# Expert shares spread by a DMA broadcast instead of TensorE, and the gate computed one chunk ahead

**Profiler page.** The page is one execution under the profiler, slowest core; times in us unless marked ns, Lnnn a source line. Parts: engine busy times, 40 slices in busy tenths (PEclk is TensorE's granted clock), DMA queues, the critical chain, the costliest instruction groups (busy, mean ns, idle before and its releaser), DMA issues. The chain is left out here.

```text
span 1365.0 us, 16645 instructions
## 1 busy us (share of the span) xinstructions
PE 1203.4 (88%) x5315; PEld 827.3 (61%) x5315; DVE 906.1 (66%) x2392; ACT 650.4 (48%) x1050; POOL 632.7 (46%) x509
## 2 busy tenths in 40 slices
PE   5978889999999957777773799999999999999998
PEld 0312477777787821111112588888888888888886
DVE  7576677767677535667657777777766777777632
ACT  3464655555556505566541543444444444444441
POOL 5698466767777532233323443333434433333321
PEclk9999999999999979899985899999999999999999
DMA  9989488778887668999831222222233332222111
GB/s 348 368 313 316 154 216 153 148 142 146 149 159 138 87 140 257 344 340 328 285 140 63 92 93 93 94 93 93 93 121 105 129 107 92 92 92 85 55 56 48
DMA packets 116224, 217.25 MB, mean 159 GB/s; under 512 B 14650, under 2 KB 19798, under 8 KB 116145
## 3 DMA queue, kind: packets, MB, share of 16 engines
q1 hardware_dynamic: 98224, 173.72, 36.9%
q0 software_dynamic: 17920, 42.61, 17.1%
HBM read 133.69 MB, written 82.62 MB: 158 GB/s over the span
## 5 line engine op out<-in xcount | busy, mean ns | idle before, releaser
L1684 POOL TENSOR_TENSOR hid_low<-work,hid_high 128x512 fp32r<-128x512 f32 (+1 forms) x80 | 107.8, 1348 | 365.6 <-ACT hid_high L1735 365.6
L468 POOL DMA_INDIRECT gsum<-arena,scatter_at x80 | 128.4, 1605 | 86.1 <-issue 85.8
L1986 PE MATMUL bank<-y_high,w_in_high 128*128 128x512 f32 (+1 forms) x400 | 160.0, 400 | 1.4 <-DVE y_low L1835 1.4
L2027 PE MATMUL bank<-w_out_high,hid_high 128*128 128x512 f32 (+1 forms) x395 | 157.6, 399 | 0.7 <-issue 0.7
L1986 PE MATMUL bank<-y_high,w_in_low 128*128 128x512 f32 (+1 forms) x400 | 156.7, 392 | 0.0
L1986 PE MATMUL bank<-y_low,w_in_high 128*128 128x512 f32 (+1 forms) x400 | 156.6, 391 | 0.0
L1486 PE MATMUL bank<-ring,ones 128*1 128x512 f32 (+1 forms) x158 | 85.9, 629 | 47.6 <-DVE ring L1386 47.6
L1282 POOL TENSOR_TENSOR square_sum<-square_sum,z_square 128x512 f32<-128x512 f32 x39 | 59.8, 1534 | 146.3 <-ACT z_square L1314 146.3
L1008 PE MATMUL bank<-w_high,sum_high 128*128 128x512 f32 x320 | 124.8, 390 | 1.1 <-DVE w_low L826 1.1
L1008 PE MATMUL bank<-w_high,sum_low 128*128 128x512 f32 x320 | 125.3, 392 | 0.0
L1008 PE MATMUL bank<-w_low,sum_high 128*128 128x512 f32 x320 | 125.3, 391 | 0.0
(11 more groups left out here) (269 smaller groups left out, 2773.3 us busy)
## 6 DMA issues: line engine op xcount, KB each, us to landing
ring<-in_x SPq DMA_DIRECT2D x55, 1024.0 KB, 9.7
gsum<-zeros SPq DMA_DIRECT2D x20, 1056.0 KB, 12.9
sum_in<-gsum SPq DMA_DIRECT2D x19, 1056.0 KB, 7.7
out<-ring SPq DMA_DIRECT2D x19, 1024.0 KB, 4.3
zbuf<-ring SPq DMA_DIRECT2D x17, 1024.0 KB, 5.4
ring<-zbuf SPq DMA_DIRECT2D x17, 1024.0 KB, 7.6
dst_row<-in_dst SPq DMA_DIRECT2D x39, 128.0 KB, 4.2
ring<-in_x SPq DMA_DIRECT2D x3, 512.0 KB, 3.4
```

The lines of the kernel that those rows point to most:

```text
L468: nc.gpsimd.indirect_dma_start(gsum[:, :], bass.IndirectOffsetOnAxis(ap=scatter_at[:, j % 4, b:b + 1], axis=0), rows_out[:, j % 4, b, :], ...
L1684: nc.gpsimd.tensor_tensor(hid_low[:, s, c, 0:width], product[:, c % 2, 0:width], hid_high[:, s, c, 0:width], ALU.subtract).then_inc(hid_lo ...
L1986: last = nc.tensor.matmul(psum[:, 0:width], w[:, k, c * P:(c + 1) * P], m[:, s, k, 0:width], start=(k == 0 and m is y_high and w is w_in_h ...
L2027: last = nc.tensor.matmul(out_bank[tile % 2][0:n, :], m[:, s, k, at], w[:, k, :], start=(k == SH and m is hid_high), stop=(k == order[-1] ...
```

**Old kernel.**

| | before |
|---|---|
| median of 3 runs | 1368.1 us (1366.57 to 1371.0) |
| profiled execution, its time | 1366.8 us |
| profiled execution, its span | 1365.0 us |
| TensorE busy in the span | 1203.4 us (88%) |
| VectorE busy | 906.1 us (66%) |
| ScalarE busy | 650.4 us (48%) |
| GpSimd busy | 632.7 us (46%) |
| TensorE busy from 880 to 1280 us | 400.0 of 400 us, granted clock 1.00 |

**Task.**

```python
x = x + gnn(layernorm(x), ...)                 # stages before
x1 = layernorm(x)                              # [10000, 512]
logits = x1 @ Wg + bg                          # 8 experts
weights, selected = top_k(logits, 2)
weights = softmax(weights)
comb = einsum('sbk,sbke->sbe', weights, one_hot(selected, 8))   # the shares
h = relu(einsum('sbd,edf->sbef', x1, W1) + b1)                  # 8 x 64 hidden
y = einsum('sbef,efd->sbed', h, W2) + b2
out = einsum('sbe,sbed->sbd', comb, y)
shared = relu(x1 @ Ws1 + bs1) @ Ws2 + bs2
x = x + out + 0.5 * shared
```

**Modification.** The shares go another way. They are evicted unsplit from the transposed tile (`comb_T`, 8 x 512), stored to DRAM (16 KB), and loaded again by two DMAs that broadcast each expert's row to 64 partitions (`share`, 128 x 4 x 512, 1 MB); VectorE multiplies by `share` in SBUF instead of by a PSUM bank. The four spreading matmuls of a group and the tables for them, built in the stage before, are gone. The gate and shared expert of group i + 1 are computed ahead of chunk 3 of group i, and ScalarE's evictions of them stand ahead of relu(3). Chunk 0 goes behind the transposes of the logits, with the two output tiles then between it and the transposes of the shares. The first product goes behind output tile 2; GpSimd's scaling of z waits for the shares' input; ScalarE's layer norm of two tiles goes behind relu(3).

```diff
 SyncE
+        def spread_shares(i, s):
+            width = sum(group_tiles(z, i))
+            sp.wait_ge(comb_ready, i + 1)
+            sp.dma_start(shares[s, :, 0:width], comb_T[:, 0:width]).then_inc(share_saved, 16)
+            wait_unless_first(sp, product_ready, HC * i)
+            sp.wait_ge(share_saved, 16 * i + 16)
+            for e in range(2):
+                sp.dma_start(share[e * HALF:(e + 1) * HALF, :, 0:width],
+                             shares[s].rearrange("(c e) n -> e c n", e=2)[e, :, 0:width].partition_broadcast(HALF)
+                             ).then_inc(share_loaded, 16)
...
                 load_z(i + 3, (r + 1) % 2)
+            spread_shares(i, r % 2)
             if not isinstance(i, int) or i > 0:
                 store(i - 1, (r - 1) % 4)
 GpSimd
+            pool.wait_ge(comb_in_ready, i + 1)
             if next_group(z, i, 2):
                 scale(i + 2, s)
 ScalarE
+        def gate_and_shared(i, s):
+            width = sum(group_tiles(z, i))
             act.wait_ge(gate_done, i + 1)
             nc.scalar.activation(logits_T[:, 0:width], gate_bank[0:NE, 0:width], ACT.Identity, ...
...
+        gate_and_shared(0, 0)
...
             act.wait_ge(comb_transposed, i + 1)
-            nc.scalar.activation(hid_low[0:COMB, s, SH, 0:width], gate_bank[0:COMB, 0:width], ACT.Copy
+            wait_unless_first(act, share_saved, 16 * i)
+            nc.scalar.activation(comb_T[:, 0:width], gate_bank[EXACT:EXACT + NE, 0:width], ACT.Copy
                                  ).then_inc(comb_ready, 1)
+            nc.scalar.activation(hid_low[0:COMB, s, SH, 0:width], gate_bank[0:COMB, 0:width], ACT.Copy)
...
             relu(2)
             hidden_high(1)
             hidden_high(2)
+            if more:
+                gate_and_shared(i + 1, 1 - s)
+            relu(3)
             if next_group(z, i, 2):
                 layernorm(i + 2, (r + 2) % 4, (0, 1))
-            relu(3)
             hidden_high(3)
 VectorE
             def weigh(c):
                 dve.wait_ge(relu_ready, HC * i + c + 1)
-                dve.wait_ge(weights_spread, HC * i + c + 1)
+                dve.wait_ge(share_loaded, 32 * i + 32)
                 wait_unless_first(dve, hid_low_ready, HC * i + c - 1)
                 nc.vector.tensor_tensor(product[:, c % 2, 0:width], relu_out[:, c, 0:width],
-                                        spread_bank[:, 0:width], ALU.mult).then_inc(product_ready, 1)
+                                        share[:, c, 0:width], ALU.mult).then_inc(product_ready, 1)
...
-            weigh(0)
             lows(2)
             if two_more:
                 add_shift(i + 2, later, 0)
                 add_shift(i + 2, later, 1)
             output(i - 1, (r - 1) % 4, 2)
+            weigh(0)
             lows(3)
...
                 shift(i + 2)
+            if more:
+                shared_rest(i + 1, 1 - s)
             weigh(3)
 TensorE
-            pe.wait_ge(y_low_ready, count_of(i, len(tiles)))
-            hidden(i, s, SH, gate_bank, gate_done)
-            expert_chunk(i, s, 0)
...
             last.then_inc(logits_back, 1)
+            expert_chunk(i, s, 0)
             transposes(0, 1)
             output(i - 1, 1 - s, 0)
             output(i - 1, 1 - s, 1)
...
             transposes(2)
             expert_chunk(i, s, 1)
-            spread(i, s, 0)
             output(i - 1, 1 - s, 2)
             transposes(3)
             expert_chunk(i, s, 2)
-            spread(i, s, 1)
             output(i - 1, 1 - s, 3)
-            spread(i, s, 2)
+            if more:
+                gate_and_shared(i + 1, 1 - s)
             expert_chunk(i, s, 3)
-            spread(i, s, 3)
```

More of the change, by code:

```diff
@@ L115, in gnn_moe_kernel @@
     zbuf = nc.dram_tensor("zbuf", [z.NG * z.GN, z.D], F32, kind="Internal").ap()
+    shares = nc.dram_tensor("shares", [2, z.NE, z.GN], F32, kind="Internal").ap()
     with ExitStack() as ctx:
@@ L134, in gnn_moe_kernel @@
         with ExitStack() as scope:
-            experts(nc, scope, z, t, bank, ident, bn2_rows, ring, ew, zbuf, out)
+            experts(nc, scope, z, t, bank, ident, bn2_rows, ring, ew, zbuf, shares, out)
 def scan_and_edges(nc, scope, z, t, bank, ident, node_affine, attn_rows, bn1, bias_rows, ring, gsum):
@@ L1085, in __init__ @@
         self.expert_no = sb("expert_no", [P, z.GT, z.NE])
-        self.pick_expert = sb("pick_expert", [P, z.HC, P], F32R)
 def combine_nodes(nc, scope, z, t, bank, ident, node_affine, attn_rows, bias_rows, bn2_rows, ring, ew, gsum, zbuf):
@@ L1107, in combine_nodes @@
     iota_i = sb("iota_i", [P, GT, NE], I32)
-    pick = [sb(f"pick{k}", [COMB, HC, P]) for k in range(2)]
-    no_weight = sb("no_weight", [P, HC * P])
     g2, b2 = sb("g2", [P, DC]), sb("b2", [P, DC])
@@ L1266, in _ @@
                                 base=-3 * NE, pattern=[[0, 1]], channel_multiplier=1).then_inc(tables, 1)
[L1267 to L1275, removed]
         nc.gpsimd.memset(square_sum[:], 0.0).then_inc(pool_summed, 1)
@@ L1400, in split_low @@
                 dve.wait_ge(e_loaded, 16 * LOADS)
-                dve.wait_ge(tables, 4)
+                dve.wait_ge(tables, 3)
                 nc.vector.tensor_scalar(w_out[:, SH, :], w_out[:, SH, :], w_out_scale[:, 0:1], None, ALU.mult
@@ L1417, in split_low @@
             if i == W_OUT + CH + 1:
-                nc.vector.tensor_scalar(ew.pick_expert[:].rearrange("p c m -> p (c m)"), no_weight[:], 0.0, None,
-                                        ALU.mult)
                 o.then(nc.vector.tensor_copy(ew.expert_no[:], iota_i[:]))
-                o.then(nc.vector.tensor_tensor(ew.pick_expert[0:COMB], pick[0][:], pick[1][:], ALU.add))
         nc.vector.memset(flags[:, :, :, 4:], 0.0)
@@ L1425, in _ @@
         nc.vector.memset(ones2[:], 1.0)
-        nc.vector.memset(no_weight[:], 0.0)
         nc.vector.memset(w_out[:, SH, :], 0.0).then_inc(e_set, 1)
@@ L1537, in in_fours, with experts @@
         step(i, i % 4)
-def experts(nc, scope, z, t, bank, ident, bn2_rows, ring, ew, zbuf, out):
+def experts(nc, scope, z, t, bank, ident, bn2_rows, ring, ew, zbuf, shares, out):
     def sb(name, shape, dt=F32):
@@ L1550, in experts @@
     w_in_high, w_in_low, w_out_high, w_out_low = ew.w_in_high, ew.w_in_low, ew.w_out_high, ew.w_out_low
-    b_hidden, expert_no, pick_expert = ew.b_hidden, ew.expert_no, ew.pick_expert
+    b_hidden, expert_no = ew.b_hidden, ew.expert_no
+    EXACT = COMB
     assert NG % 4 == 0
@@ L1568, in experts @@
     y_high, y_low = sb("y_high", [P, 2, DC, GN], F32R), sb("y_low", [P, 2, DC, GN], F32R)
-    logits_T = sb("logits_T", [NE, GN])
+    of_expert = sb("of_expert", [EXACT + NE, GN])
+    logits_T, comb_T = of_expert[0:NE], of_expert[EXACT:EXACT + NE]
+    share = sb("share", [P, HC, GN])
     top, top_at = sb("top", [P, GT, 8]), sb("top_at", [P, GT, 8], U32)
@@ L1574, in experts @@
     chosen = [sb(f"chosen{k}", [P, GT, NE]) for k in range(2)]
-    comb = sb("comb", [P, GT, NE])
     comb_high = sb("comb_high", [P, GT, NE], F32R)
     comb_in = sb("comb_in", [P, GT, P])
+    comb = comb_in[:, :, EXACT:EXACT + NE]
     shared_relu = sb("shared_relu", [P, GN])
@@ L1594, in experts @@
               "comb_ready"))
-    hidden_done, relu_ready, weights_spread, product_ready, hid_high_ready, hid_low_ready = map(
-        sem, ("hidden_done", "hidden_relu_ready", "weights_spread", "product_ready",
-              "hid_high_ready", "hid_low_ready"))
+    share_saved, share_loaded = sem("share_saved"), sem("share_loaded")
+    hidden_done, relu_ready, product_ready, hid_high_ready, hid_low_ready = map(
+        sem, ("hidden_done", "hidden_relu_ready", "product_ready", "hid_high_ready", "hid_low_ready"))
     out_done, out_ready = sem("out_done"), sem("out_ready")
     t_bank, hid_bank, out_bank = bank[0:2], bank[2:4], bank[4:6]
-    gate_bank, spread_bank = bank[6], bank[7]
+    gate_bank = bank[6]
     logits_rows = gate_bank[:, 0:GT * NE].rearrange("p (t e) -> p t e", t=GT)
@@ L1716, in high @@
                                      ACT.Copy).then_inc(y_high_ready, 1)
+        def gate_and_shared(i, s):
+            width = sum(group_tiles(z, i))
+            act.wait_ge(gate_done, i + 1)
+            nc.scalar.activation(logits_T[:, 0:width], gate_bank[0:NE, 0:width], ACT.Identity,
+                                 bias=b_hidden[0:NE, SH:CH]).then_inc(logits_ready, 1)
+            wait_unless_first(act, shared_low, i)
+            nc.scalar.activation(shared_relu[HALF:P, 0:width], gate_bank[HALF:P, 0:width], ACT.Relu,
+                                 bias=b_hidden[HALF:P, SH:CH]).then_inc(shared_ready, 1)
+            act.wait_ge(shared_ready, i + 1)
+            nc.scalar.activation(hid_low[HALF:P, s, SH, 0:width], shared_relu[HALF:P, 0:width], ACT.Copy)
+            nc.scalar.activation(hid_high[HALF:P, s, SH, 0:width], shared_relu[HALF:P, 0:width], ACT.Copy
+                                 ).then_inc(shared_high, 1)
         layernorm(0, 0, range(GT))
@@ L1736, in hidden_high @@
```

(12 more changed lines are left out.)

**Predicted.** TensorE was taken as the bound, but made to wait for a loop of 31.0 us a group, 0.4 more than before: about 8 us over nineteen groups, plus perhaps 5 us for the first; predicted 1379 us, range 1351 to 1402.

**Outcome.** Run time went up by 2.4%.

The changed kernel took 1403.3 us (median, 1398.97 to 1404.17) against 1369.6 us of the kernel before in the same comparison: ratio 1.0237, 95% interval 1.0218 to 1.0255. It is slower by 34 us.

What follows compares the result with a forecast made beforehand.

Steps and rivals of the forecast that it cites:

- what the removal saves: TensorE, each group: four matmuls of 512 columns fewer, 0.93 us, allowing 29.6 us a group, about 18 us over twenty groups.
- the loop: From the eviction of shares through store, broadcast, products and next logits back to that eviction: 31.0 us a group, 0.4 more.
- the length of the broadcast: Reload of the shares, 1 MB: 5.4 us if it goes like the plain load of 1 MB.
- the store's estimate: Store of the 16 KB of shares to DRAM, after their eviction: estimated 2.5 us, at most 5.4 us.
- The six handovers of 0.1 us: Handovers within the loop: some six of 0.1 us, taking it from 30.4 to 31.0 us a group.
- The first group's filling: First group, with no output tiles to hide the round trip: perhaps 5 us more.
- the case of a slower broadcast: Broadcast slower than a plain load: each microsecond costs 19 us in all; no separate chance given.
- The way to the other side: Store and broadcast under 6.5 us instead of 7.9: loop closes within TensorE's 29.6 us, 1353 us; faster by over 0.3%: 0.35.

**Why the prediction was half right.**

**The measured outcome and its main cause.** The change made the kernel 34 us slower (ratio 1.0237), since it put a DMA round trip into a loop that TensorE has to wait for. The shares are evicted, stored to DRAM, broadcast back, multiplied, and behind that come, in the fixed order of VectorE and ScalarE, the last y_low, the third product and the eviction of the next group's gate, on which TensorE's next group hangs. With the DMA traffic kept but nobody waiting for it the kernel took 1345.8 us, ratio 0.9858. With the order of the change, the spreading matmuls and no DMA it took 1370.7 us, ratio 1.0013, so the order did no harm. The loop takes 31.8 us where TensorE's own work takes 29.5 us (and took 30.6 with the spreading matmuls), and behind TensorE's wait its clock falls in about every second group, which makes 32.6 us in the mean. What made the trip too long is that each of its two broadcasts goes to only 64 partitions: with the same 1 MB sent by two DMAs to all 128 partitions (which gives both halves the same expert's shares) the kernel took 1344.6 us, ratio 0.9865.

**Right, and a little low: what the removal saves.** The prediction took 0.93 us a group for the four spreading matmuls. In the change's order a group takes 30.61 us with these matmuls, and 29.50 us without them when the trip is made only once: 1.1 us.

**Right: the loop.** The prediction said that TensorE would come to wait for the round trip, and laid the loop out step by step. Measured, from the last y_low to the end of the third product it was 6.9 us as forecast, from the logits to the next eviction of shares 12.7 against 12.5, with the clock up. TensorE's new wait, 2.2 us ahead of the transposes of the next group's logits, stands at the point where this loop closes on TensorE.

**Wrong: the length of the broadcast.** The prediction let the broadcast of 1 MB go like a plain load of 1 MB, 5.4 us, and the store 2.5 us, 7.9 together. Measured, the store took 1.5 us and the broadcast 7.7 us: 9.2. So the broadcast was 2.3 us longer than forecast, and by luck the store's estimate was 1.0 us too high and hid a part of that. Each of the two DMAs goes to 64 partitions, and these move mostly 170 to 260 GB/s even where the DMA engines are 90% busy, where a store of 1 MB from 128 partitions moves about 390. The kernel's plain load of x, cut into two halves of 64 partitions, fell to 179 to 268 GB/s as well, with z to 128 partitions right behind it at 365 to 417. The same broadcast to 128 partitions took 5.4 us, as the plain load, brought the first product from 9.8 to 7.5 us behind the eviction, and the kernel to ratio 0.9865. The Trainium skill, page SBUF — State Buffer, section Door 1: The DMA port swizzle, says that partitions 0 to 63 reach only 8 of the 16 ports through which DMA gets at SBUF, and gives 196 GB/s for them against 328 GB/s for 128 partitions, both at 1 MiB. The trace agrees in kind: over the slices of the halved x the mean is 214 GB/s, over those of z 386. Issuing the halves from two queues at once changed nothing that can be told from the noise (ratio 1.0215, the product still 9.6 us behind). The Trainium skill, page SBUF — State Buffer, section "Can I just issue two DMAs to hit both halves?", says that such transfers serialize. This run agrees: one half landed 5.1 us after its issue, the other 7.5.

**Wrong by omission: TensorE's clock.** The prediction priced the wait as waiting alone and left out what it does to the clock. TensorE stood idle 2.0 to 2.4 us once a group, and in nine of sixteen groups its granted clock then fell from 2.4 to 1.2 GHz for some 3 us, in which matmuls start 0.43 us apart instead of 0.23: 1.6 us lost each time, 0.86 us a group in the mean. With nine matmuls put into each wait, of no use to the result, a group took 31.76 instead of 32.62 us and the kernel got 10 us faster, 1393.4 us.

**Small terms.** The six handovers of 0.1 us were counted on top of distances that had most of them in already, about 0.5 us too much. In all, the forecast loop of 31.0 us was 0.8 short of the loop as it ran with the clock up, and another 0.86 came from the clock: so 0.4 us more per group was forecast, and 2.06 us measured. The first group's filling was put at 5 us; the first two groups together cost about 1.5. So 11 us were forecast of the 34 us measured. (The prediction's own terms, 8 and 5 us on top of 1368.1, add up to 1381 and not to its 1379.) It had named the case of a slower broadcast, at 19 us for each microsecond; that covers the 0.8 us by which the loop with the clock up was longer than forecast, and not the clock.

**The way to the other side.** The prediction said that with store and broadcast under 6.5 us the loop would close inside TensorE's own time, at 1353 us. It is so, and already at a little more: at 6.9 us (1025.17 to 1032.02, with the broadcast to 128 partitions) a group took 29.5 us, and the ratio was 0.9865, which is 1350 us on the 1368 us of before. That form doesn't compute the reference; one that does and spans 128 partitions was not tried.

**What to carry to other kernels.**

Before a matmul that spreads data is replaced by a DMA, lay out the loop from the data's making through its use to the engine that bounds the kernel: the work saved counts only if the loop still closes within that engine's own time, and beyond this every microsecond is paid in each round. Price a DMA by a row with the same partition span, not only the same bytes, and let each transfer span all 128 partitions where it can. Here that alone was the difference between ratio 1.0237 and 0.9865. A wait on TensorE costs more than its length if the clock falls behind it: this loop was 2.3 us longer than TensorE's own work and lost 3.1 us a group.

**What the runs showed of the hardware.**

- 512 KB to 64 partitions land nearly as late as 1 MB to 128: 4.8 us where the half was sent alone, against 5.4 us for the plain load. Two such halves from two queues landed 5.1 and 7.5 us after their issue.
- After a wait of 2.0 to 2.4 us on TensorE, with some 30 us of full work ahead of it, the granted clock fell from 2.4 to 1.2 GHz for some 3 us in nine groups of sixteen and stayed up in the others. Which of them it would be can't be read from the waits' lengths (2.04 to 2.33 us with the fall, 2.10 to 2.40 us without). With matmuls put into the wait the granted clock was 1.00 from 880 to 1340 us.
- One megabyte more of DMA per group, with the DMA engines busy 0.46 of the time instead of 0.29, did not lengthen a group in which nobody waited for it: 29.50 us with this traffic and without.
- A store of 16 KB to DRAM let the DMA that hangs on it be issued 1.5 us after its own issue.
